# First attention: projections of queries and keys on the four quarters of the array, values weighed group by group, scores in two banks, the order of a round changed

## The diff under test

Queries and keys of both images are projected together, in two halves of 196 columns, each as four products of 64 x 64 weights on the four quarters of the array, into two banks of their own (4 and 5); before, each image's was one product of 128 x 128 weights, half of them zero, and 392 columns, into bank 0. The values are projected in two halves of 196 columns. In the weighing of values, each product of 96 columns is split in two, one for each group of 64 rows of the result, with 34 columns each; the results of both groups now stand at the same columns, so one normalising instruction reads all 128 partitions, where there were two of 64. Scores use banks 2 and 3 in every round, where they took 2 and 3 or 4 and 5 in turn; so the wait for the subtraction, at the end of a round, is for that of the round itself. That wait now stands ahead of the last piece of work of the round, and the transposes of values moved from round 1 to the end of round 0. ScalarE's lists are reordered (the tokens are gathered a unit earlier), and VectorE's statistics of a finished unit moved from round 3 to round 1, a unit later.

```diff
@@ -35,7 +35,7 @@
 HEADS_R = 8
 HEADS_T = HEADS_R // 2
 UNITS = BP * NI
-VW = 48
+VW, VN = 48, 34
 ATT_SCALE = 16 ** -0.5
 BN_EPS = 1e-6
 GN_EPS = 1e-5
@@ -407,7 +407,8 @@
         sq_out = sem("sq_out")
         affine_ready = sem("affine_ready")
         tok_ready = sem("tok_ready")
-        proj_done = sem("proj_done")
+        qk_done = sem("qk_done")
+        v_done = sem("v_done")
         proj_copied = sem("proj_copied")
         kbd_ready = sem("kbd_ready")
         vtr_done = sem("vtr_done")
@@ -482,23 +483,21 @@
 
             return buf[:, e * ELT + r:e * ELT + r + 4 * (SP - 1) + 1:4]
 
-        def score_banks(k):
-
-            first = 2 + 2 * (k % 2)
-            return first, first + 1
+        score_banks = 2, 3
+        qk_bank = 4
 
         def by_tile(t):
 
             return t.rearrange("p (j i) -> p i j", i=2)
 
-        def units(eng, unit, peel=1):
+        def units(eng, unit, peel=1, tail=1):
 
             for u in range(peel):
                 unit(u, u % 2, u == 0, False)
-            with eng.Fori(0, (UNITS - 1 - peel) // 2) as i:
+            with eng.Fori(0, (UNITS - tail - peel) // 2) as i:
                 unit(peel + 2 * i, peel % 2, False, False)
                 unit(peel + 1 + 2 * i, 1 - peel % 2, False, False)
-            for u in range(peel + (UNITS - 1 - peel) // 2 * 2, UNITS):
+            for u in range(peel + (UNITS - tail - peel) // 2 * 2, UNITS):
                 unit(u, u % 2, False, u == UNITS - 1)
 
         def await_ring_tile(eng, step):
@@ -847,11 +846,11 @@
                                      ).then_inc(tok_ready, 1)
 
             def copy_qk(u, up, b2):
-                act.wait_ge(proj_done, 3 * u + b2 + 1)
-                nc.scalar.activation(qk_sb[up][b2][:, 0:UT], PS[:, 0, 0:UT], ACT.Copy).then_inc(proj_copied, 1)
+                act.wait_ge(qk_done, u + 1)
+                nc.scalar.activation(qk_sb[up][b2][:, 0:UT], PS[:, qk_bank + b2, 0:UT], ACT.Copy).then_inc(proj_copied, 1)
 
             def copy_v(u, up):
-                act.wait_ge(proj_done, 3 * u + 3)
+                act.wait_ge(v_done, u + 1)
                 nc.scalar.activation(v_ch[up][:, :, :, 0:S], PS[:, 0, 0:UT].rearrange("p (e s r) -> p e r s", e=2, r=4),
                                      ACT.Relu).then_inc(proj_copied, 1)
 
@@ -880,6 +879,7 @@
             for b2 in range(2):
                 copy_qk(0, 0, b2)
             copy_v(0, 0)
+            gather(1, 1)
 
             def unit(u, up, first, last):
                 for k in range(4):
@@ -887,20 +887,20 @@
                     if not (first and k == 0):
                         copy_transposed(n - 1, (k - 1) % 4)
                     exponentials(n, k)
-                    if k in (1, 2):
-                        place_values(u, up, k - 1)
-                    if not last:
-                        if k == 0:
-                            gather(u + 1, 1 - up)
-                        elif k < 3:
-                            copy_qk(u + 1, 1 - up, k - 1)
-                        else:
-                            copy_v(u + 1, 1 - up)
+                    if k < 2:
+                        place_values(u, up, k)
+                    elif not last:
+                        copy_qk(u + 1, 1 - up, k - 2)
+                    if k == 2 and not (isinstance(u, int) and (u == STATS_UNIT or u + 2 >= UNITS)):
+                        gather(u + 2, up)
+                    if k == 3 and not last:
+                        copy_v(u + 1, 1 - up)
                 if isinstance(u, int) and u == STATS_UNIT:
                     group_roots(1)
                     nc.scalar.preload_act_table(ACT.Exp)
                     act.wait_ge(affine_ready, 2)
-            units(act, unit, peel=PEEL)
+                    gather(u + 2, up)
+            units(act, unit, peel=PEEL, tail=3)
             copy_transposed(4 * UNITS - 1, 3)
 
 
@@ -1094,7 +1094,7 @@
             dve.wait_ge(bufs_zeroed, 2)
 
             def subtract_max(n, k):
-                b0, b1 = score_banks(k)
+                b0, b1 = score_banks
                 bank = PS[:, b0:b1 + 1, 0:HEADS_T * SP].rearrange("p i (j s) -> p i j s", s=SP)[:, :, :, 0:S]
                 dve.wait_ge(s_done, n + 1)
                 nc.vector.tensor_reduce(by_tile(row_max[k % 2]), bank, AX_X, ALU.max).then_inc(max_done, 1)
@@ -1109,15 +1109,13 @@
 
                 b2, e = k // 2, k % 2
                 rd = rden[k % 2].rearrange("p (j q) -> p j q", q=2)
-                o = PS[:, 6, 0:8 * VW].rearrange("p (j r n) -> p j r n", j=4, r=2)
+                o = PS[:, 6, 0:4 * VW].rearrange("p (j n) -> p j n", j=4)
                 dve.wait_ge(pv_done, n + 1)
-                nc.vector.reciprocal(rd, o[:, :, 0, 32:34]).then_inc(rden_done, 1)
+                nc.vector.reciprocal(rd, o[:, :, 32:34]).then_inc(rden_done, 1)
                 dve.wait_ge(rden_done, n + 1)
-                for r in range(2):
-                    rows = slice(r * SP, (r + 1) * SP)
-                    dst = o_tok[up][rows, e, :, b2, :].rearrange("p q (j d) -> p j q d", j=4)
-                    i = nc.vector.tensor_tensor(dst, o[rows, :, r, 0:32].rearrange("p j (q d) -> p j q d", q=2),
-                                                rd[rows].unsqueeze(3).to_broadcast([SP, 4, 2, 16]), ALU.mult)
+                dst = o_tok[up][:, e, :, b2, :].rearrange("p q (j d) -> p j q d", j=4)
+                i = nc.vector.tensor_tensor(dst, o[:, :, 0:32].rearrange("p j (q d) -> p j q d", q=2),
+                                            rd.unsqueeze(3).to_broadcast([P, 4, 2, 16]), ALU.mult)
                 i.then_inc(norm_done, 1)
 
             def order_tokens(u, up):
@@ -1142,8 +1140,8 @@
                             affine(group_stats(3, 1, CHUNKS), PAIRS_OF_TURN[1])
                     if k == 3 and not first:
                         order_tokens(u - 1, 1 - up)
-                    if k == 3 and not (isinstance(u, int) and u < 3):
-                        unit_stats(u - 3)
+                    if k == 1 and not (isinstance(u, int) and u < 4):
+                        unit_stats(u - 4)
                     if isinstance(u, int) and u < STATS_UNIT:
                         step(stats(STATS_OF[n]))
 
@@ -1155,7 +1153,7 @@
             normalise(4 * UNITS - 1, 3, 1)
             order_tokens(UNITS - 1, 1)
 
-            for u in range(UNITS - 3, UNITS):
+            for u in range(UNITS - 4, UNITS):
                 dve.wait_ge(added, u + 1)
                 unit_stats(u)
             dve.wait_ge(x1_stats, UNITS)
@@ -1267,16 +1265,30 @@
             for k in range(2):
                 pair_means(0, k)
 
-            def project_qk(u, up, b2):
-                if b2 == 0:
-                    pe.wait_ge(tok_ready, u + 1)
-                if not (isinstance(u, int) and u == 0 and b2 == 0):
-                    pe.wait_ge(proj_copied, 3 * u + b2)
-                nc.tensor.matmul(PS[:, 0, 0:UT], wqk_T[b2], tok[up], start=True, stop=True).then_inc(proj_done, 1)
-
-            def project_v(u, up):
-                pe.wait_ge(proj_copied, 3 * u + 2)
-                nc.tensor.matmul(PS[:, 0, 0:UT], wv_T, tok[up], start=True, stop=True).then_inc(proj_done, 1)
+            def await_project(u):
+
+                pe.wait_ge(tok_ready, u + 1)
+                if not (isinstance(u, int) and u == 0):
+                    pe.wait_ge(proj_copied, 3 * u)
+
+            def project_qk(up, h):
+
+                cols = slice(h * ELT, (h + 1) * ELT)
+                for half in range(2):
+                    dst = slice(half * C, (half + 1) * C)
+                    for b2 in range(2):
+                        rows = slice(b2 * C, (b2 + 1) * C)
+                        i = nc.tensor.matmul(PS[dst, qk_bank + b2, cols], wqk_T[b2][rows, dst], tok[up][rows, cols],
+                                             start=True, stop=True)
+                if h == 1:
+                    i.then_inc(qk_done, 1)
+
+            def project_v(up, h):
+
+                cols = slice(h * ELT, (h + 1) * ELT)
+                i = nc.tensor.matmul(PS[:, 0, cols], wv_T, tok[up][:, cols], start=True, stop=True)
+                if h == 1:
+                    i.then_inc(v_done, 1)
 
             def transpose_v(u, up):
 
@@ -1294,7 +1306,7 @@
                 if isinstance(n, int) and n == 0:
                     pe.wait_ge(kbd_ready, 1)
                 for r in range(2):
-                    for i, bank in enumerate(score_banks(k)):
+                    for i, bank in enumerate(score_banks):
                         rows = slice(i * SP, (i + 1) * SP)
                         dst = PS[r * SP:(r + 1) * SP, bank, 0:HEADS_T * SP].rearrange("p (h s) -> p h s", s=SP)[:, :, 0:S]
                         mm = nc.tensor.matmul(dst, residue(qk_sb[up][b2], e, r)[rows], k_bd[k][rows, r],
@@ -1310,64 +1322,78 @@
                                             probs[k][:, 2 * j:2 * j + 2, :].rearrange("p h s -> p (h s)"), ident)
                 i.then_inc(pt_done, 1)
 
```

(66 more changed lines are left out.)

## The program it belongs to

```python
x = x + _L0_conv_ref(_gn(x), qk_w, v_w, ...)      # first attention, the part touched
x = x + _L1_conv_ref(_gn(x), w_out, b_out)        # local attention, not touched

# inside _L0_conv_ref: 16 * 8 * 8 windows of 49 tokens, C = 64, 4 heads of 16 channels (HEADS * DH = C)
qk = (tok @ qk_w.T)                                # queries and keys
attn = softmax(einsum('bhqd,bhkd->bhqk', q, k) * DH ** -0.5)
v = relu(tok @ v_w.T)
o = einsum('bhqk,bhkd->bhqd', attn, v)
```

## The kernel as it stood

| | before |
|---|---|
| time, median of 3 runs | 1821.26 us |
| profiled execution, its own time | 1828.49 us |
| span of the profiled execution | 1826.7 us |
| granted TensorE clock, mean | 0.946 |
| busy over the span: TensorE, VectorE, ScalarE, GpSimd | 1461.7, 1532.3, 1052.0, 1187.1 us |
| granted clock, 100 to 400 us and 400 to 800 us (first attention) | 0.99 and 0.99 |
| granted clock, 800 to 880 us | 0.65 |
| the subtraction of the maximum (line 1104), mean of one | 568 ns |
| the copies of a transposed output (line 1131), mean of one | 513 ns, two a unit |
| the eight weight loads of one weighing of values (line 1321), 610.98 us on | 0.97 us |
| weight loads of a round's scores (line 1300), 610.04 us on | 0.33 us for eight |

### One profiled run, no edit

One profiled execution on the slowest core, in us unless ns is written; L12 is line 12 of the kernel. 1 busy time (PEld: TensorE's weight loads), 2 busy tenths in 40 slices (PEclk: granted clock), 3 DMA queues, 4 the chain that ended last, 5 costly groups with the idle time before them and its releaser, 6 DMA issues.

```text
span 1826.7 us, 54921 instructions
## 1 busy us (share of the span) xinstructions
PE 1461.7 (80%) x22057; PEld 766.9 (42%) x22057; DVE 1532.3 (84%) x2231; ACT 1052.0 (58%) x1883; POOL 1187.1 (65%) x860
## 2 busy tenths in 40 slices
PE   5889999999999999946667877769687786867745
PEld 3667777777777777730122221212222122213322
DVE  5987777777777777769999999999989999896924
ACT  3567776666677777645454836667474665544300
POOL 4435554455444555410789899999999999996600
PEclk9999999999999999977789899999989999998878
DMA  8702010202014202032222225241332522117069
GB/s 331 271 14 53 18 53 18 53 18 53 13 48 81 53 18 53 18 108 60 61 50 70 59 50 127 50 110 32 72 92 50 126 50 50 26 44 278 21 266 403
DMA packets 106857, 156.07 MB, mean 85 GB/s; under 512 B 71362, under 2 KB 83650, under 8 KB 100034
## 3 DMA queue, kind: packets, MB, share of 16 engines
q1 hardware_dynamic: 106690, 153.60, 29.1%
HBM read 81.92 MB, written 65.20 MB: 81 GB/s over the span
## 4 chain that ended last, share of the span: by engine, by line
PE 37%; POOL 24%; DVE 18%; issue 13%; ACT 4%; SPq 1%; DVEq 1%; DMA 1%; POOLq 0%; ACTq 0%
POOL arena L801 18%; PE PS L1321 8%; PE PS L1309 6%; PE PS L1445 5%; PE PS L1275 4%; POOL arena L812 4%; PE PS L1300 4%; DVE arena L1213 3%; DVE arena L1104 3%; PE PS L1468 2%; DVE arena L1100 2%; PE PS L1279 2%; DVE consts L1152 2%; PE PS L1393 2%; DVE arena L1186 2%
## 5 line engine op out<-in xcount | busy, mean ns | idle before, releaser
L801 POOL TENSOR_TENSOR arena<-arena 128x2016 f32<-128x2016 f32 (+2 forms) x168 | 605.9, 3658 | 85.6 <-PE PS L1393 85.6
L1213 DVE TENSOR_TENSOR arena<-arena,PS 128x1568 f32<-128x1568 f32 x348 | 610.1, 1778 | 37.3 <-PE PS L1445 31.7
L1445 PE MATMUL PS<-arena,consts 32*32 32x392 f32 x12800 | 390.6, 512 | 101.5 <-DVE arena L1213 66.8
L767 POOL TENSOR_TENSOR arena<-arena,consts 128x196 f32<-128x196 f32 x512 | 294.7, 612 | 159.7 <-ACT arena L851 159.7
L992 ACT ACTIVATE PS<-arena 128x392 f32<-128x392 f32 x348 | 173.0, 499 | 281.9 <-DVE arena L1213 279.5
L1393 PE MATMUL PS<-arena,consts 128*32 128x504 f32 (+2 forms) x1664 | 222.7, 610 | 111.5 <-POOL arena L801 65.2
L1445 PEld LDWEIGHTS PS<-arena,consts 32*32 32x32 f32 x12800 | 137.5, 104 | 356.8 <-DVE arena L1213 206.0
L1321 PE MATMUL PS<-arena 128*128 128x96 f32 x2048 | 265.0, 272 | 3.5 <-ACT arena L864 2.0
L1321 PEld LDWEIGHTS PS<-arena 128*128 128x128 f32 x2048 | 249.1, 192 | 6.1 <-issue 3.9
L774 POOL TENSOR_TENSOR arena<-arena 128x392 f32 (+1 forms) x64 | 78.4, 1225 | 254.5 <-DVE arena L1131 254.5
L876 ACT ACTIVATE arena<-PS 128x512 f32<-128x512 f32 x256 | 151.8, 593 | 105.5 <-PE PS L1309 105.5
(11 more groups left out here) (105 smaller groups left out, 1693.5 us busy)
## 6 DMA issues: line engine op xcount, KB each, us to landing
arena<-x_wide_dram SPq DMA_DIRECT2D x256, 82.5 KB, 2.1
arena<-x_wide_dram SPq DMA_DIRECT2D x32, 660.0 KB, 8.1
x_wide_dram<-arena SPq DMA_DIRECT2D x12, 1125.0 KB
arena<-in_x_dram SPq DMA_DIRECT2D x8, 1568.0 KB, 14.9
x_wide_dram<-arena SPq DMA_DIRECT2D x64, 196.0 KB, 4.8
x_dram<-arena SPq DMA_DIRECT2D x8, 1568.0 KB, 7.7
attn_dram<-arena SPq DMA_DIRECT2D x256, 49.0 KB, 3.0
arena<-x_dram SPq DMA_DIRECT2D x8, 1568.0 KB, 18.1
```

What stands on the lines that cost most here:

```text
L767: i = nc.gpsimd.tensor_tensor(k_bd[k][:, r], keys.unsqueeze(1).to_broadcast([P, HEADS_T, S]), head_mask.unsqueeze(2).to_broadcast([P, HEAD ...
L801: nc.gpsimd.tensor_tensor(tile, x_part, by, ALU.mult).then_inc(pool_tile, 1)
L1213: nc.vector.tensor_tensor(by_channel(v_tiles[n % V_RING]), shifted_values(half, k), over_channels(PS[:, 2 + n % W_BANKS, 0:PIX]), ALU.mult ...
L1445: mm = nc.tensor.matmul(PS[dst, 4 + i, 0:PIX], ident[src, src], tile[src, c * PIX:(c + 1) * PIX], start=done == 0, stop=done == NK - 1)
```

## Forecast, written ahead of the run

The prediction took TensorE to bound the kernel; gains of 1.25 us less 0.35 us of waits made 0.9 us a unit, 58 us over 64 units, with later stages unchanged: 1763 us, range 1735 to 1800 us.

## Measured

The edit saved 1.6% of the run time.

| | before | after |
|---|---|---|
| time, median | 1821.14 us (4 runs, 1819.59 to 1821.42) | 1792.93 us (4 runs, 1784.08 to 1800.13) |
| ratio, 95% interval | | 0.9843 (0.9802 to 0.9884) |
| span of the profiled execution, its mean granted clock | 1826.7 us, 0.946 | 1797.0 us, 0.920 |
| a steady unit (units 8 to 62) | 11.71 us | 11.01 us |
| from round 0 of unit 0 to round 0 of unit 8 | 109.0 us | 123.6 us |

What follows compares the result with a forecast made beforehand.

Steps and rivals of the forecast that it cites:

- TensorE bounds the kernel, a unit takes 11.8 us: Between 400 and 800 us: TensorE busy 376 of 400 us at clock 0.99; 34 units there, 11.8 us each.
- 0.9 us a unit, over all 64 units: Whole attention loop: gains of 1.25 less 0.35 of waits save 0.9 us a unit, 58 us over 64 units.
- The weighing saves 0.05 to 0.1 us a round, since it loads as many weights: Weighing of values, a 0.87 us step: far fewer columns but equal weight loads, so only 0.3 us a unit saved.
- The quartered projection saves 0.45 us a unit: Projection of queries and keys: two halves cost 1.1 us where two projections cost 1.56, 0.45 us less.
- The exponentials' wait of 0.53 us goes: TensorE's wait for the exponentials should go, since transposes of values leave the place ahead of it: 0.5 us gained.
- The shared score banks cost 0.35 us a unit: Wait for the subtraction: 0.1 us in rounds 0 and 3, some 0.2 more after round 3 behind the output copy.
- The strongest way to the other side: Late subtraction delays scores 0.5 us every round, split weighing gains nothing: about 1 us a unit lost, 1860 us; slower 0.09.

## Afterwards

### Why the prediction was wrong

The forecast was 1763 us, 58 us less than before; the kernel took 1793, 28 us less. The direction was right and the time lay within the range of 1735 to 1800, but half of the gain was missing. The main cause of what was gained is the weighing: changed alone it gave a steady unit of 11.17 us (11.71 before, 11.01 with everything) and 1787.5 us, and with the weighing put back the rest of the change took 1828.5 us, more than the kernel before. The main cause of what was missing is TensorE's clock in the first eight units, which no step of the forecast had: the two traces are 29.7 us apart, and of the 28 us missing there 22 lie in these units. With the statistics moved, which keeps the clock, these units got 21 us back in the trace and the kernel 12 us by its median (the intervals of the two ratios touch).

- **"TensorE bounds the kernel, a unit takes 11.8 us."** Right for the steady units, 11.71 us, and it still does at 11.01.
- **0.9 us a unit, over all 64 units.** The failed step. The saving of a steady unit, sized at 0.9 us where it came out at 0.70, was multiplied by all units as though they were alike. In the first six VectorE also makes the statistics of the input, and over the first eight units the change lost 14.6 us, where 7 us of gain were counted. The clock fell behind a wait of 1.45 us for VectorE, and again behind one of 1.99 us; it was at half for 78.5 us in all, and units went from 12.2 to 17.7 us. With nothing but the statistics taken out of the round ahead of that wait, same instructions and same amount, the first eight units took 102.6 us instead of 123.6 and the median fell from 1793 to 1781 us. The waits alone, at full clock, cost no such thing: at 102.6 us these units are faster than before (109.0). The length of the wait does not decide alone either: with the old weighing put back into the changed kernel TensorE waited 1.40 us at the same place in four units and kept its clock. As far as these runs tell, the long wait and the thinner weighing act together; why that is so stays open.
- **The weighing saves 0.05 to 0.1 us a round, since it loads as many weights.** The mechanism was wrong and the term three to five times too small: it fell from 0.87 to 0.59 us. Sixteen loads of 64 columns took 0.55 us where eight of 128 took 0.97, so the same number of weight columns costs little more than half when it goes in turn to two halves of the array. The Trainium skill, "TensorEngine Tiling (Array Packing)", section Key Properties, says that different tiles can execute weight loads and products in parallel. The trace is in line with that: sixteen pairs of load and product took 0.59 us. No run separates it from other reasons.
- **The quartered projection saves 0.45 us a unit.** It saved 0.58. But what came with it was left out: the value projection in two halves costs 0.37 us more, and the transposes ahead of the split weighing 0.09 us more in each round, 0.36 a unit. That the latter belongs to the weighing shows both ways: with the old weighing put back the distance is again 0.50 us, and with the weighing changed alone it is 0.58. The same page of the Trainium skill says that a change of tiling mode drains TensorE. The 0.09 us fit that; no run measured a drain by itself.
- **The exponentials' wait of 0.53 us goes.** It went, though in the run with the weighing alone it grew to 0.59: with the old weighing and the new order it was gone too, so the reordering took it away, not the shorter work.
- **The shared score banks cost 0.35 us a unit.** They cost 0.77, 0.21 in round 3 and 0.56 in round 0. The work ahead of the wait was sized rightly: scores, transposes of probabilities and weighing took 1.80 us, where 1.85 was counted. But TensorE could go on only 2.01 us into round 3 and 2.37 us into round 0, where VectorE copies the output ahead of the maximum. The forecast had 1.9 to 2.0, and some 0.2 more in round 0. With the old weighing put back the two waits together are 0.51 us, so 0.26 of the 0.77 came with the shorter weighing. The wait stands ahead of the transposes of values and output; put behind three of the four, it cost next to nothing: unit 10.29 us, kernel 1736 us. The banks alone, in the old order, cost 91 us (1911 against 1820).
- The sum came out at 0.70 a unit instead of 0.9 only because terms that were 0.98 us too low (0.82 of it the weighing) met 1.15 us of cost that was too low or left out (0.42 of waits, 0.37 and 0.36 above). In the 55 steady units that is 39 us, where 0.9 would have made 50; so of the missing gain 11 us lie there and 22 in the first units (together more than the 28 us missing, since nearly 6 us were gained before the first unit and behind the last).

The strongest way to the other side was named as the subtraction coming late behind VectorE's other work. That is what happened, but in the first units and through the clock, and not by 0.5 us in every round. Its price of 1860 us was also too low for its own terms: 0.5 us in four rounds, less the 0.95 us of gains that it leaves, is 1.05 us a unit, or some 1888 us.

### What to carry to other kernels

Cut the program into its stretches before you multiply a saving: the units in which another engine has extra work are another case, and a wait that moves onto TensorE there can cost more than its own length. Read PEclk beside a busy share: TensorE 99% busy at 0.50 did less work here than 81% busy at 1.00. And when a wait moves, look at which instruction it stands in front of: three transposes moved ahead of it were worth twice what the whole change brought.

### What the runs showed of the hardware

- With the weighing of 34 columns the clock fell behind each of the longest waits that TensorE had at full clock in the first units: 1.45 and 1.99 us (changed kernel), 1.46 (two extra products ahead of the wait), 2.78 (statistics moved), 1.60, 1.60 and 2.12 (weighing alone), 1.55 and 1.61 (wait behind three transposes). It held through waits of up to 1.20 us. With the old weighing of 96 columns it held through 1.40 us four times (weighing put back), 1.69 us twice and 1.77 us once (kernel before), and fell behind 2.22 us (kernel before), 1.93 and 1.51 us (weighing put back).
- The length of a wait does not decide alone. With the score banks shared in the old order, all 55 steady units have the same wait of 1.3 us, and the clock fell in ten of them. In its first units two waits of 1.57 us and two of 2.34 us brought one fall each and left the clock up once each.
- Once low, it did not come back with work: for 51.2 us it stayed at half while TensorE was busy 39.5 of 40 us. With the old weighing of 96 columns the falls of the first attention lasted 3.4 us (one in the kernel before, 15 of 15 with two banks alone), and 3.4 and 13.7 us with the weighing put back. With products of 34 columns they lasted 3.4 to 51.2 us. The Trainium skill, "TensorE: Matmul & The Clock Gate", section What's actually happening, says that the throttled state is the default and that activity releases it. That agrees with the falls behind idle stretches; that a TensorE busy by the profile stays throttled for 51 us is something that the measurement shows beside it. Which part of the work brings the clock back wasn't isolated.
- In two profiled runs (with two extra products, and with the wait behind three transposes) the score products took 0.94 us from the first unit to 48 and to 67 us, although PEclk reads 1.00 there: the durations of products tell the clock where its record has not begun. This luck of the first units is also the likely source of the spread of the changed kernel's times, 1784 to 1800 us. Its two longer executions have a mean clock of 0.920 and 0.929, its two shorter ones 0.936 and 0.937; in which stage the clock was lost was not shown. The kernel before spread over 2 us in four executions and over 11 us in seven others.
- 1024 columns of weights for the weighing took 0.97 us as eight loads of 128 columns and 0.55 us as sixteen of 64.
